# A graph network, a mixer and a sparse expert layer in one kernel: x in row blocks of 120 and 5, the layer-0 addition later in the table turn, tiles placed by chunk, pieces in pairs at both ends, two scatters a turn

## The chip, the core and the metric

The kernel runs on one core of a Trainium2 chip. The metric is the device time in microseconds of one execution. The engines are named as in the profile: PE (TensorE), DVE (VectorE), ACT (ScalarE), POOL (GpSimd) and SP (SyncE, which here issues the plain DMAs).

## The reference

3125 nodes with 256 features each and 50,000 edges, sorted by destination. Three blocks follow each other: a graph network of three layers, a mixer with attention of 4 heads (its sum goes to the same residual), and eight experts of which each node takes its best two.

```python
xn = layernorm(x)
h = xn
for l in range(3):
    agg = segment_sum(h[src], dst, 3125)
    z = (1 + eps[l]) * h + agg
    m = relu(z @ W1[l] + b1[l]) @ W2[l] + b2[l]
    h = relu(layer_norm(m + h, gamma[l], beta[l]))
qkv = xn @ w_qkv + b_qkv                      # 4 heads of 64
attn = softmax(einsum('bhnd,bhne->bhde', k * scale, v))
y = xn + einsum('bhde,bhne->bhnd', attn, q)
mix = y + gelu(layernorm(y) @ w_fc1 + b_fc1) @ w_fc2 + b_fc2
x = x + h + mix
tokens = layernorm(x)
p = softmax(tokens @ router_w.T)              # best 2 of 8, weights scaled to sum 1
out = x + tokens + sum_e combine[:, e] * (gelu(tokens @ w1[e] + b1[e]) @ w2[e] + b2[e])
```

## The kernel before

The nodes are 25 tiles (NT) of 125 rows (P), and seven chunks (NC) of four tiles, the last of one. A feature block is 128 of the 256 features (KD = 2). The program is written by hand for each engine: every engine runs its own list of instructions in order, and semaphores tie the lists together. Schedules that belong together are written as loops over the same `turn`, so that a number in a table moves work on all engines at once. The stages follow each other in this order.

**Start.** SP loads x with six DMAs (`load_x`, line 435), each a block of tiles as [125 rows, tiles, 256], then the weights. For each tile DVE computes the layer norm (`stats` L1031, `norm` L1039, `aggr`), ACT the copy in 8 bits (`high`), DVE its remainder (`low`, L1043, four tiles behind), and PE transposes and multiplies (L613, L616). PE takes 25 tiles before the weights are folded.

**Folding of the weights.** DVE and PE hand small matrices to and fro (DVE L1066 to L1103). Between them DVE counts edges: `count_below(n)` does n of 24 operations L1060, each of which counts the edges whose destination lies below a tile's first node. The counts give where in the edge list each tile's window starts.

**Mixer.** One tile after another through PE L681, L689, L699, L707. The rest of the counts runs in the tiles 2 to 7 of this loop; at tile 8 (T_WIN) DVE computes the window starts (L1110 to L1128), and SP loads the windows of edges.

**Table turns.** For each tile a dense table source by destination is built from the edge list, as one-hot products. Turn `turn` handles `sources` of a tile, `places` of the tile two turns back in seven groups g (DVE L1254, the last by L1258 and L1260), PE `count` (L742), ACT `evict` (L1691), PE `first_sums` (L759) with layer 0's aggregation. From turn 9 on layer 0's tiles run in the same turns, one a turn: PE mlp1 (L800), ACT relu1 (L1702), a turn later PE mlp2 (L814), DVE `pre_ln` (L1290 adds the residual, L1294 and L1295 are its statistics), POOL the reciprocal root (L1823, L1824, L1903), ACT `normed` (L1707), POOL L1905 and L1906, ACT `relu2` (L1713, L1715), and PE `h_T` (L826) with ACT `z_next` (L1720).

**Layers 1 and 2.** The aggregation of a chunk is eight dense pieces `dense` (L783), one for each feature block f and part a of four: 12 or 14 matmuls of 500 columns. The table PIECES lists them, one a turn; DENSE is their number, 56, and AT[l] the turn at which layer l begins (0, 29, 85). When a chunk's fourth part is done, DVE adds (`add_sums`, L1281). FIRST[l][t] is the turn of mlp1 for tile t: in layers 1 and 2 AT[l] + 12 to AT[l] + 15 for the first four, then AT[l] + 8 + 2t, a tile in every second turn. `due(l, turn)` gives the tiles of a turn. In layer 1, turn AT[1] + 24 has `judge`, whose value PE multiplies at L936. Layer 2 adds the residual and the tokens' norm (DVE L1348 to L1358), the router (PE L842, L853), and for the tiles of a finished group `choose` (DVE L1368 to L1380), PE L863 to L867 and `place` (DVE L1390 to L1412).

**Scatters.** POOL writes the rows of the first 14 tiles to their experts' areas, 28 indirect DMAs (L1941), from turn 126 on: three a turn for seven turns, then one a turn.

**Units.** 64 units of 128 rows of one expert each: PE L878, L888, L899. UNIT_AT = 142 is their first turn, TURNS = 148 the number of turns. The combined rows go out through SP.

## Time and profile before

| | |
|---|---|
| median of 3 runs | 1261.14 us (1259.33 to 1263.57) |
| profiled execution | 1259.05 us, span 1257.2 us |
| mean granted PE clock | 0.913 |
| busy: PE, DVE, ACT, POOL | 1041.6, 660.3, 360.0, 482.6 us |
| instructions | 20782 |

The span is the part of the execution that the profiler sees. The predicted sum is made against the profiled execution. The chain of waits in the page is followed back from the last instruction, so its stretches add up to the span; the shares of busy time do not.

### The profile page before, as it was taken

The page shows a single profiled execution, that of the slowest core. Times are in us where ns is not written, and L with a number is a line of the kernel's source. Part 1 is how long each engine was busy: PE and PEld are TensorE (multiplying, and loading weights), DVE is VectorE, ACT ScalarE, POOL GpSimd, SP SyncE. Part 2 cuts the span into 40 slices and gives each one's busy share as a digit, 9 for nine tenths or more (in the row PEclk, how much of TensorE's full clock was granted, in tenths as well). Part 3 has the DMA queues.
Part 4 walks back from the last instruction along what each step waited for, and adds up shares of the span by engine and source line. Part 5 has one row for each costly group of instructions (what it writes and reads, how often), then busy time and mean ns, then how long its engine had stood idle before and what let it go on. Part 6 is the DMA issues. An engine that isn't in the chain of part 4 may idle for free.

```text
span 1257.2 us, 20782 instructions
## 1 busy us (share of the span) xinstructions
PE 1041.6 (83%) x7252; PEld 792.2 (63%) x7252; DVE 660.3 (53%) x1553; ACT 360.0 (29%) x1077; POOL 482.6 (38%) x724
## 2 busy tenths in 40 slices
PE   3879999968988888897899998999997656999840
PEld 2738999946777777784465555555554455888730
DVE  2766222389988888622474333235555334556633
ACT  1403333224444545522021122112110112444410
POOL 2428554000133433334242223223224752685735
PEclk9858999967999999999899999999998876899985
DMA  4410110071000000020000000400000213555634
GB/s 126 136 58 2 13 44 21 22 243 46 2 1 2 1 2 1 1 89 22 22 1 1 1 1 1 121 10 1 2 1 16 60 52 108 160 155 154 182 110 130
DMA packets 71601, 66.60 MB, mean 53 GB/s; under 512 B 26498, under 2 KB 67806, under 8 KB 71319
## 3 DMA queue, kind: packets, MB, share of 16 engines
q1 hardware_dynamic: 58695, 52.30, 13.7%
q0 software_dynamic: 12800, 12.92, 4.1%
q8 instruction: 62, 1.02, 0.3%
q14 instruction: 44, 0.36, 0.1%
HBM read 40.70 MB, written 32.78 MB: 58 GB/s over the span
## 4 chain that ended last, share of the span: by engine, by line
PE 65%; DVE 15%; POOL 8%; issue 5%; DMA 3%; ACT 2%; SPq 1%; POOLq 0%; DVEq 0%
PE bank L783 14%; PE bank L759 10%; PE bank L699 5%; PE bank L814 5%; PE bank L707 5%; PE bank L888 5%; PE bank L899 4%; PE bank L800 3%; PE bank L742 3%; POOL small L1824 2%; POOL xs_rows L1941 2%; DVE tokens L1254 2%; DVE work L1290 2%; DVE small L1294 2%; PE bank L681 2%
## 5 line engine op out<-in xcount | busy, mean ns | idle before, releaser
L1823 POOL TENSOR_SCALAR small<-small 125x1 f32<-125x1 f32 x150 | 43.6, 291 | 507.2 <-DVE small L1295 393.9
L759 PE MATMUL bank<-arena,HsA 125*128 125x250 fp8e4 (+1 forms) x1300 | 161.8, 266 | 0.0
L783 PE MATMUL bank<-arena 125*128 125x500 fp8e4 (+1 forms) x700 | 148.0, 364 | 0.0
L783 PE MATMUL bank<-arena,HsA 125*128 125x500 fp8e4 (+1 forms) x700 | 147.3, 365 | 0.0
L1691 ACT ACTIVATE arena<-bank 125x500 fp8e4<-125x500 f32 (+1 forms) x175 | 94.9, 546 | 121.0 <-PE bank L742 120.8
L759 PEld LDWEIGHTS bank<-arena,HsA 125*128 125x128 f16 x1300 | 116.3, 97 | 11.0
L783 PEld LDWEIGHTS bank<-arena,HsA 125*128 125x128 f16 x700 | 67.5, 104 | 67.6 <-issue 6.6
L783 PEld LDWEIGHTS bank<-arena 125*128 125x128 f16 x700 | 66.6, 100 | 67.7 <-issue 7.5
L1290 DVE TENSOR_TENSOR work<-bank,rows_area 125x256 f32<-125x256 f32 x75 | 31.9, 425 | 144.9 <-PE bank L814 143.6
L1254 DVE TENSOR_TENSOR tokens<-tokens 128x1024 f16<-128x1024 f16 x150 | 104.3, 721 | 3.3 <-PE bank L742 3.1
L1713 ACT ACTIVATE rows_area<-work 125x256 f32<-125x256 f32 x75 | 31.3, 417 | 253.6 <-DVE work L1302 230.3
L742 PE MATMUL bank<-tokens 128*128 128x125 f16 x625 | 67.6, 229 | 42.6 <-DVE tokens L1254 42.4
L1824 POOL TENSOR_TENSOR small<-small 125x1 f32<-125x1 f32 x150 | 94.3, 629 | 12.5
L814 PE MATMUL bank<-work 128*125 128x256 f32 x300 | 84.4, 406 | 5.8 <-ACT work L1702 5.8
L1958 POOL DMA_INDIRECT arena<-ys_rows,work x50 | 65.3, 1305 | 48.0 <-issue 42.3
L800 PEld LDWEIGHTS bank<-zT,work 128*128 128x128 f32 x600 | 79.4, 198 | 6.1
L888 PE MATMUL bank<-arena 128*128 128x128 f32 x512 | 73.4, 289 | 11.4 <-ACT arena L1740 7.3
L800 PE MATMUL bank<-zT,work 128*128 128x125 f32 x600 | 82.2, 281 | 0.0
L742 PEld LDWEIGHTS bank<-tokens 128*128 128x128 f16 x625 | 45.7, 102 | 56.3 <-DVE tokens L1254 53.2
L888 PEld LDWEIGHTS bank<-arena 128*128 128x128 f32 x512 | 65.3, 200 | 17.7 <-ACT arena L1740 9.6
L1941 POOL DMA_INDIRECT xs_rows<-tokens,work x50 | 64.6, 1291 | 30.6 <-issue 27.4
L699 PEld LDWEIGHTS bank<-arena 128*128 128x128 f32 x600 | 72.2, 195 | 1.6
(250 smaller groups left out, 1807.6 us busy)
## 6 DMA issues: line engine op xcount, KB each, us to landing
arena<-xs_rows SPq DMA_DIRECT2D x64, 128.0 KB, 3.1
ys_rows<-arena SPq DMA_DIRECT2D x64, 128.0 KB, 3.1
xs_rows<-in_x SPq DMA_DIRECT2D x2, 3125.0 KB, 21.1
arena<-in_L_ffn_w SPq DMA_DIRECT2D x16, 256.0 KB, 3.4
h_rows<-rows_area SPq DMA_DIRECT2D x5, 625.0 KB
acc_rows<-tokens SPq DMA_DIRECT2D x5, 625.0 KB
tokens<-acc_rows SPq DMA_DIRECT2D x5, 625.0 KB
out_x<-rows_area SPq DMA_DIRECT2D x25, 125.0 KB
```

What stands on the lines that cost most here:

```text
L699: i = mm(o, lhsT=fc1[:, k, m * 128:(m + 1) * 128], rhs=hmT[:, t % 2, k, :], start=(k == 0), stop=(k == KD - 1))
L742: i = mm(bank[2 + n % 2][:, tile_cols(ii)], lhsT=oh[:, n % 2, ii, :], rhs=oh[:, n % 2, 4 + ii, 0:P], start=True, stop=True)
L759: ins = mm(bank[4 + f][:, 0:w * P], lhsT=HsA[:, i, part, f * 128:(f + 1) * 128], rhs=table[:, at:at + w, i, :], start=(i == 0 and part == ...
L783: ins = mm(bank[b][:, 0:w * P], lhsT=hs_of(l)[:, i, part, f * 128:(f + 1) * 128], rhs=table[:, 4 * c:4 * c + w, i, :], start=(i == 0 and p ...
L800: i = mm(bank[6][:, tile_cols(m)], lhsT=W1[:, k, m * 128:(m + 1) * 128], rhs=zT[:, k, tile_cols(t)], start=(k == 0), stop=(k == KD - 1))
L814: i = mm(bank[7][0:P, 0:D], lhsT=tTs[:, n % 2, k, :], rhs=W2[:, k, :], start=(k == 0), stop=(k == KD - 1))
L888: i = mm(bank[1 + q % 2][:, m * 128:(m + 1) * 128], lhsT=wcur[:, q % 3, k * D + m * 128:k * D + (m + 1) * 128], rhs=xT[:, q % 2, k, :], st ...
L1254: v.tensor_tensor(oh[:, n % 2, :, :].rearrange("p c (n w) -> p c n w", w=2), pairs(Vd[:, j % 2, 8 * g:8 * g + 8, :], 64), in_pairs(iota1, ...
L1691: a.activation(table[:, j, 4 * g:4 * g + w, :].rearrange("p i d -> p (i d)"), bank[2 + n % 2][0:P, 0:w * P], ACT.Copy, scale=0.125, satura ...
L1824: return g.tensor_tensor(r, e, half[0:P, :], ALU.pow)
L1941: g.indirect_dma_start(out=xs_drams[n], out_offset=bass.IndirectOffsetOnAxis(ap=pos[:, k, t:t + 1], axis=0), in_=tok[:, t, :], in_offset=N ...
L1958: g.indirect_dma_start(out=yg[:, t % 4, k, :], out_offset=None, in_=ys_drams[n], in_offset=bass.IndirectOffsetOnAxis(ap=pos[:, k, t:t + 1] ...
```

## The change

Five things change. x comes in twelve DMAs instead of six, rows 0 to 119 and rows 120 to 124 of each block, and the load of the edge list's destinations stands ahead of tiles 8 and following, split the same way. In the table turn the layer-0 addition and its statistics (`pre_ln`) follow places 3 and 4 instead of preceding them, and ACT's `normed` stands after the eviction of group 5 instead of 4. The edge counts move ahead: sixteen and then eight in the folding stage, none in the mixer, so that T_WIN is 2, and `low` moves from the norm loop into the mixer's. Layers 1 and 2 take 48 turns instead of 56: the first four and the last four entries of PIECES have two pieces, the second of which is issued behind mlp2 and `pre_ln` of layers 1 and 2; and tiles begin in runs of four as soon as their chunk has been summed (the first eight in one run). The layers begin at turns 31 and 79, the units at 129. The scatters are two a turn.

```diff
-        DENSE = 8 * NC
-        AT = [0, NT + 4, NT + 4 + DENSE]
-        FIRST = [[t + 9 for t in range(NT)]] + [[AT[l] + (12 + t if t < 4 else 8 + 2 * t) for t in range(NT)] for l in (1, 2)]
-        UNIT_AT = AT[2] + DENSE + 1
+        DENSE = 8 * NC - 8
+        AT = [0, NT + 6, NT + 6 + DENSE]
+        FIRST = [[t + 9 for t in range(NT)]] + [[AT[l] + (8 + t if t < 8 else min(4 + 8 * (t // 4) + t % 4, DENSE))
+                                                 for t in range(NT)] for l in (1, 2)]
+        UNIT_AT = AT[2] + DENSE + 2
...
-        PIECES = [(c, f, a) for h in range(2) for c in range(2) for f in range(KD) for a in (2 * h, 2 * h + 1)]
-        PIECES += [(c, f, a) for c in range(2, NC) for f in range(KD) for a in range(4)]
+        PIECES = [[(c, f, 0), (c, f, 1)] for c in range(2) for f in range(KD)]
+        PIECES += [[(c, f, a)] for c in range(2) for f in range(KD) for a in (2, 3)]
+        PIECES += [[(c, f, a)] for c in range(2, NC - 1) for f in range(KD) for a in range(4)]
+        PIECES += [[(NC - 1, f, a), (NC - 1, f, a + 1)] for f in range(KD) for a in (0, 2)]
...
-        T_WIN = 8
+        T_WIN = 2
+        WIDE = 120
...
-                sp.dma_start(x_all[:, first:first + count, :],
-                             x[first * P:(first + count) * P, :].rearrange("(t p) d -> p t d", p=P)).then_inc(x_ld[nth], 16)
+                rows = x[first * P:(first + count) * P, :].rearrange("(t p) d -> p t d", p=P)
+                for r in (slice(0, WIDE), slice(WIDE, P)):
+                    sp.dma_start(x_all[r, first:first + count, :], rows[r, :, :]).then_inc(x_ld[nth], 16)
...
-                for l in (1, 2):
-                    if 0 <= turn - AT[l] < DENSE:
-                        dense(l, turn - AT[l])
+                pieces = pieces_due(turn)
+                for l, piece in pieces[:1]:
+                    dense(l, piece)
...
                         mlp2(l, t)
+                for l, piece in pieces[1:]:
+                    dense(l, piece)
...
-                for fn, lag in ((stats, 0), (norm, 2), (aggr, 0), (low, 4)):
+                for fn, lag in ((stats, 0), (norm, 2), (aggr, 0)):
...
-            count_below(8)
+            count_below(16)
...
-            count_below(2)
+            count_below(8)
...
-            count_below(4)
...
-                if 2 <= t < T_WIN:
-                    count_below((NT - 1 - next_tile[0]) // (T_WIN - t) + 1)
...
-                for t in due(0, turn - 1):
-                    pre_ln(0, t)
                 if 0 <= t0 < NT:
                     places(t0, 3)
                 if 0 <= t0 < NT:
                     places(t0, 4)
+                for t in due(0, turn - 1):
+                    pre_ln(0, t)
...
-                    if g == 4:
+                    if g == 5:
                         for t in due(0, turn - 1):
                             normed(t)
...
-                some_scatters(3 if turn < SHORT else 1, turn)
+                some_scatters(2, turn)
```

What this does to the engines' lists, at three places. First DVE, around the addition in a table turn. Before (L1290 the addition, L1244 `ranks`, L1254 the pieces of `places`):

```order
L1254 TENSOR_TENSOR tokens<-tokens 128x1024 [waits b_tab]
L1244 TENSOR_TENSOR tokens<-tokens 128x2176 [waits b_v,b_rkd]
L1290 TENSOR_TENSOR work<-bank,rows_area 125x256 [waits l_h,l_hi,l_hb,l_m2]
L1294 BN_STATS small<-work 125x6 [waits l_mv,l_pre]
L1295 BN_AGGR small<-small 125x2 [waits v_own]
L1254 TENSOR_TENSOR tokens<-tokens 128x1024 [waits b_tab] x3
L1258 TENSOR_TENSOR tokens<-tokens 128x128 [waits b_tab]
L1260 TENSOR_TENSOR tokens<-tokens 128x128
```

And after, with the same lines ten further down (L1264, L1254, L1300, L1304, L1305, L1268, L1270):

```order
L1264 TENSOR_TENSOR tokens<-tokens 128x1024 [waits b_tab]
L1254 TENSOR_TENSOR tokens<-tokens 128x2176 [waits b_v,b_rkd]
L1264 TENSOR_TENSOR tokens<-tokens 128x1024 [waits b_tab] x2
L1300 TENSOR_TENSOR work<-bank,rows_area 125x256 [waits l_h,l_hi,l_hb,l_m2]
L1304 BN_STATS small<-work 125x6 [waits l_mv,l_pre]
L1305 BN_AGGR small<-small 125x2 [waits v_own]
L1264 TENSOR_TENSOR tokens<-tokens 128x1024 [waits b_tab]
L1268 TENSOR_TENSOR tokens<-tokens 128x128 [waits b_tab]
L1270 TENSOR_TENSOR tokens<-tokens 128x128
```

Two pieces of `places` now stand ahead of the addition that waits for mlp2 (l_m2).

Second PE, at the end of layer 0 and before the first mlp1 of layer 1. Before (L783 are dense pieces, L800 mlp1, L814 mlp2, L826 `h_T`; a piece has 12 or 14 matmuls):

```order
L826 MATMUL bank<-ident,rows_area 128x125 x2
L783 MATMUL bank<-arena 128x500 x14
L800 MATMUL bank<-zT,work 128x125 x4
L814 MATMUL bank<-work 125x256 x2
L826 MATMUL bank<-ident,rows_area 128x125 x2
L783 MATMUL bank<-arena 128x500 x12
L826 MATMUL bank<-ident,rows_area 128x125 x2
L783 MATMUL bank<-arena 128x500 x86
```

After (L794 the pieces, L811 mlp1, L825 mlp2, L837 `h_T`):

```order
L837 MATMUL bank<-ident,rows_area 128x125 x2
L794 MATMUL bank<-arena 128x500 x26
L811 MATMUL bank<-zT,work 128x125 x4
L825 MATMUL bank<-work 125x256 x2
L837 MATMUL bank<-ident,rows_area 128x125 x2
L794 MATMUL bank<-arena 128x500 x26
L837 MATMUL bank<-ident,rows_area 128x125 x2
L794 MATMUL bank<-arena 128x500 x60
```

Two pieces, 26 matmuls, stand in a turn of layer 0's last tiles instead of one, and the run behind the last of them has five pieces instead of seven.

Third POOL, at the first scatters. Before (L1941 a scatter, L1823 and L1824 the pair for a reciprocal root, L1891 `hb`, the residual with its bias):

```order
L1933 TENSOR_TENSOR small<-small 125x14
L1823 TENSOR_SCALAR small<-small 125x1
L1824 TENSOR_TENSOR small<-small 125x1
L1891 TENSOR_TENSOR rows_area<-rows_area,work 125x256
L1941 DMA xs_rows<-tokens,work 4480x256 x3
L1823 TENSOR_SCALAR small<-small 125x1
L1824 TENSOR_TENSOR small<-small 125x1
L1941 DMA xs_rows<-tokens,work 4480x256 x3
```

After (L1953, L1835, L1836, L1903):

```order
L1945 TENSOR_TENSOR small<-small 125x14
L1903 TENSOR_TENSOR rows_area<-rows_area,work 125x256
L1953 DMA xs_rows<-tokens,work 4480x256 x2
L1835 TENSOR_SCALAR small<-small 125x1
L1836 TENSOR_TENSOR small<-small 125x1
L1903 TENSOR_TENSOR rows_area<-rows_area,work 125x256
L1953 DMA xs_rows<-tokens,work 4480x256 x2
L1835 TENSOR_SCALAR small<-small 125x1
L1836 TENSOR_TENSOR small<-small 125x1
L1835 TENSOR_SCALAR small<-small 125x1
L1836 TENSOR_TENSOR small<-small 125x1
L1903 TENSOR_TENSOR rows_area<-rows_area,work 125x256
```

Two scatters stand together instead of three, and the turns of a run of tiles have two pairs each.

## Rows read from the trace of the kernel before

**Rows 1.** Page, part 1: busy us, share, count.

```profile
PE 1041.6 (83%) x7252; PEld 792.2 (63%) x7252; DVE 660.3 (53%) x1553; ACT 360.0 (29%) x1077; POOL 482.6 (38%) x724
```

**Rows 2.** Chain that ended last, 0 to 60: start, us, what.

```profile
14.30 18.87 DMA tokens<-in_x
...
43.28 0.21 PE bank L613 x2
...
44.37 0.21 PE bank L613 x2
...
57.49 0.77 DVE arena L1066 x2
```

**Rows 3.** Windows: span, busy per engine (count), PEclk, DMA share, GB/s.

```profile
8.00:11.00 3.00, 1.57 (x5) 1.41 (x6) 1.32 (x5) 1.62 (x3) 1.65 (x4) 1.00 0.34 120
...
31.00:34.00 3.00, 0.01 (x1) 0.01 (x1) 0.81 (x4) 0.03 (x1) 0.00 (x0) 0.50 1.04 296
```

**Rows 4.** Timeline of DVE, 69.5 to 86: start, us, instruction [idle <-releaser].

```profile
70.19 0.76 DVE L1080 COPY arena<-bank 128x256 f32<-128x256 f32 x2 [1.74 <-PE bank L645]
...
75.24 0.93 DVE L1087 TENSOR_REDUCE arena<-bank 64x1 f32<-64x64 f32 x4 [2.87 <-PE bank L652]
...
80.50 0.58 DVE L1060 SCALAR_TENSOR_TENSOR arena<-arena 125x400 f32<-125x400 f32 x1
...
81.12 0.58 DVE L1060 SCALAR_TENSOR_TENSOR arena<-arena 125x400 f32<-125x400 f32 x1
```

**Rows 5.** Windows, one turn of the table stage (columns as rows 3).

```profile
407.42:419.33 11.91, 10.13 (x111) 8.88 (x111) 9.90 (x22) 5.92 (x16) 4.47 (x6) 1.00 0.01 1
```

**Rows 6.** Groups by line, 336.2:545: xcount | busy, mean ns | idle.

```profile
L742 PE MATMUL bank<-tokens 128*128 128x125 f16 x438 | 45.1, 219 | 31.9 <-DVE tokens L1254 31.9
...
L1707 ACT ACTIVATE work<-work,small 125x256 f32<-125x256 f32 x18 | 10.6, 590 | 0.0
...
L1290 DVE TENSOR_TENSOR work<-bank,rows_area 125x256 f32<-125x256 f32 x18 | 7.6, 425 | 30.7 <-PE bank L814 30.7
```

**Rows 7.** Timeline of all engines, 413 to 420.

```profile
414.54 0.61 ACT L1702 ACTIVATE work<-bank,small 128x125 f32<-128x125 f32 x2
...
418.26 1.03 PE L814 MATMUL bank<-work 128*125 128x256 f32 x4
```

**Rows 8.** Timeline of PE, 571 to 638: the end of layer 0.

```profile
579.42 1.13 PE L814 MATMUL bank<-work 128*125 128x256 f32 x4 [1.97 <-ACT work L1702]
...
581.46 2.71 PE L783 MATMUL bank<-arena 125*128 125x500 fp8e4 x12
...
587.46 1.13 PE L814 MATMUL bank<-work 128*125 128x256 f32 x4 [2.40 <-ACT work L1702]
...
604.06 0.65 PE L826 MATMUL bank<-ident,rows_area 125*128 125x125 f32 x2 [3.62 <-ACT zT L1720]
```

**Rows 9.** Timeline of PE in layer 1.

```profile
677.08 0.27 PE L936 MATMUL bank<-ident,small 128*1 128x128 f32 x1 [1.95 <-DVE small L1326]
...
802.50 0.43 PE L826 MATMUL bank<-ident,rows_area 125*128 125x125 f32 x2 [0.86 <-ACT rows_area L1713]
```

**Rows 10.** Windows: last chunk of layer 1, two stretches of layer 2.

```profile
765.55:790.92 25.37, 18.08 (x158) 15.76 (x157) 8.78 (x23) 6.00 (x20) 8.35 (x16) 0.87 0.00 1
829.12:959.16 130.04, 119.63 (x669) 72.61 (x668) 72.17 (x183) 22.76 (x78) 38.47 (x80) 0.96 0.00 1
959.16:1047.56 88.40, 57.56 (x338) 41.53 (x338) 32.20 (x76) 11.92 (x44) 53.63 (x68) 0.80 0.25 71
```

**Rows 11.** Timeline of PE, 940 to 960.

```profile
949.55 0.35 PE L863 MATMUL bank<-work 125*125 125x112 f16 x1 [7.14 <-DVE work L1379]
```

**Rows 12.** Groups by line of POOL, 965 to 1045 (columns as rows 6).

```profile
L1941 POOL DMA_INDIRECT xs_rows<-tokens,work x28 | 35.5, 1268 | 13.0 <-issue 13.0
L1824 POOL TENSOR_TENSOR small<-small 125x1 f32<-125x1 f32 x16 | 9.2, 574 | 1.3
L1891 POOL TENSOR_TENSOR rows_area<-rows_area,work 125x256 f32<-125x256 f32 x8 | 5.4, 676 | 0.0
```

29 lines of the change are left out of this document (17 added, 12 removed).

## The prediction

> **What bounds the kernel now.** I read four views in this order. The page says that TensorE (PE) is busy for 83% of the span [rows 1], so a stretch gets shorter in two ways only: PE's idle time in it goes, or work that is not PE's stops setting the pace. The chain then says where PE is not the pace. At the start the chain is a transfer: 18.87 us of waiting for x, and only behind it the run of layer-norm tiles, one in 1.09 us (43.28 to 44.37), up to 57.49, where the folding of the weights begins [rows 2]. In the windows the x loads move 120 GB/s at a DMA share of 0.34, and the loads of 128 rows behind them 296 GB/s at 1.04 [rows 3]. So x is not slow because memory is slow.
>
> Then the table stage. In one turn of 11.91 us PE is busy 10.13 and VectorE (DVE) 9.90: neither is the bound [rows 5]. The groups show a mutual wait: 18 times DVE stands before the addition L1290 for PE's mlp2 (30.7 us, 1.7 each), and L742 on PE waits for DVE's table pieces L1254, which are queued behind L1290 (31.9 us, 1.77 each) [rows 6].
>
> The timelines show the rest: the end of layer 0, where PE waits on the chain of a single tile [rows 8], the judge and the last chunk of layer 1 [rows 9, 10], the choosing of experts [rows 11] and the stretch with the scatters, where PE is busy 57.56 of 88.40 us [rows 10].
>
> **The change part by part,** against the profiled execution (1259.05 us).
>
> *Head.* The same bytes of x go out as rows 0:120 and 120:125, 12 transfers instead of 6. No row shows a 120-row load. Its rate is bounded by 120 GB/s (no change) and 296 GB/s [rows 3]. I take the upper end, because the 125-row loads leave two thirds of the DMA share free. 3.2 MB then take 10.8 us, not 27, and PE finds every tile ready. The Trainium skill says this in "DMA: Bandwidth & Descriptors", section "Why a DMA increments its semaphore by 16 and not by 1": a transfer uses the largest number of engines up to 16 that divides its slowest dimension, so 125 rows get 5 and 120 rows 15. The trace agrees with the 5 (a share of 0.34 is 5.4 of 16); with 15 the estimate would be 360 GB/s and 9 us for x.
> With x early, PE walks through 25 tiles at 1.09 us = 27.2 us from about 10.5 us on (its first tiles already run in the window at 8 to 11 [rows 3]): the end is near 38 instead of 57.49, **-19.5**. DVE's share of a tile shrinks, since `low` leaves this loop.
> The counting of the edges moves up. One count is 0.62 us (80.50 to 81.12). Sixteen instead of eight stand before the copy L1080, which waits 1.74 now: 8 x 0.62 - 1.74 = +3.2. Eight instead of two stand before L1087, which waits 2.87: 6 x 0.62 - 2.87 = +0.9. [rows 4] The counts that ran between the first mix tiles are gone, but the window starts come at tile 2 instead of 8 into a fill where DVE paces PE: I take +0.7 net. If DVE's cover there were gone altogether, the three rows of starts and the 25 moved `low` would cost about 5. Sum of the head: -19.5 + 3.2 + 0.9 + 0.7 = **-14.7** (bounds: 0 gained on x gives +4.8; 10 to 18 gained if x is fast).
>
> *Table turns.* L1290 to L1295 move behind places 3 and 4, two pieces of DVE work (0.7 us each) later; the mlp2 they need ends 1.7 us after DVE arrives now [rows 6], so DVE hardly waits, and L742 gets its pieces sooner. Below, the turn is bounded by PE's 10.13; above by 11.91 [rows 5]. ACT's `normed` (0.59 us [rows 6]) now follows the eviction of group 5 and stands in front of the last one, and it starts the chain to relu1. I put the turn at PE's 10.13 and that 0.59, 10.8 with rounding. Sixteen such turns: 16 x (11.9 - 10.8) = **-17.6** (bounds 0 and 28).
>
> *Between layer 0 and 1.* Thirteen pieces (2.7 us each [rows 8]) stand ahead of the first mlp1 of layer 1 before and after. Two leave turns 29 and 30, whose PE is filled with table work (-2.7 to -5.4), two leave the run at the end (-5.4), and four go into turns 31 to 34. There a turn lasts 8.04 us (579.42 to 587.46), of which PE waits 1.97 to 2.40 for ACT's relu1, and before L826 of the last tile 3.62 [rows 8]. A second piece of 2.7 lengthens each of three turns by 1.15 (the rest falls into the wait; PE's own sum is 1.13 + 0.67 + 0.4 + 5.4 + 1.05 + relu1's 0.6 = 9.2), and the fourth is covered by the 3.62: +3.5. Sum -4.6 to -7.3; slow clock after the idle time may go too. I take **-7**.
>
> *Layer 1.* The pieces of the last chunk (125 columns) come two a turn: its eight turns, 25.37 us with PE busy 18.08 [rows 10], become four. I put these at 4 us each: -9.4. Against it: tiles now come four turns in a row and then four turns without, and where a run ends PE meets a wait like the 0.86 before L826; of the kind that stands once a chunk now (0.3) there is one already. Six chunks x 0.6 = +3.5. The judge at turn 24 has the additions of the previous run in front of it on DVE; its wait of 1.95 [rows 9] can grow to about 5.7: +3.8. Sum **-2** (-9 to +5).
>
> *Layer 2 and scatters.* From the first mlp1 to the first turn of scatters are 130.04 us now [rows 10], in 29 turns; after the change 28: -2.8 for a piece. The 7.14 us before L863 [rows 11] arise because `choose` (twelve short operations on DVE) stands behind a tile's addition and norm; in the new order the turn of `choose` is one without an addition: I leave 1.2, -5.9 (bounds 0 and -7.1). With the wait goes the slow clock behind it: this stretch has a granted clock of 0.96 [rows 10], some 5 us in 120, of which I take half: -2.4. Waits at the end of each run of tiles: +2.5. So -8.6.
> From there to unit 0 it is 88.40 us with PE busy 57.56 [rows 10]. Here POOL is the bound. One scatter with its gaps takes (35.5 + 13.0)/28 = 1.73 us, 28 of them 48.5 [rows 12], and in the new order about 19 pairs of L1823/L1824 (0.87 us) and nine L1891 (0.68 [rows 12]) stand between them, 22.6: the last scatter comes 71 us after the first turn of scatters, unit 0 seven later, as now. 88.4 - 78 = -10.4. Sum **-19** (-8 to -28). Two a turn instead of three let POOL's rsqrt steps through, for which DVE waits.
>
> *Units and tail.* Not touched but for starting earlier: 0, bounds 3 either way.
>
> Sum: -14.7 - 17.6 - 7 - 2 - 19 = -60.3. 1259.05 - 60.3 = 1198.8 profiled. The median of the runs is 2.1 us above the profiled time: 1200. The terms' roundings mostly lean to the careful side, so I write **1199**.
>
> **The rivals.**
> *The table turn stays.* ACT takes over the wait: `normed` behind group 5 delays POOL's normalising and the relu by an eviction or two, and PE waits for relu1 instead. For it speaks that four engines hand one tile around in each turn; against it that relu1 is done by 415.15 and mlp2 starts at 418.26, 3.1 us of slack [rows 7]. Then 2 of the 17.6 come: 1199 + 15 = 1214. Chance 0.15.
> *x stays slow,* since the extra transfers cost issue time on SP or 120 rows move no faster. For it: each load's issue blocks SP, and no row shows another result. Against it: the free DMA share [rows 3]. The head becomes +4.8: 1199 + 19.5 = 1218. Chance 0.07. The part then does not do what it says.
> *The scatters give it back:* with tiles in runs, POOL has several pairs per scatter, PE and DVE wait for L1824 as before, and 88.4 stays: 1199 + 10, 1209; with the waits at the run ends twice as dear as I put them 1215. Chance 0.15.
> *More than the sum:* the turn falls to 10.2 (-27) and POOL's gaps shrink (-5): 1184. Chance 0.18.
> *Slower than before.* One mechanism: in the table turn the tile's chain closes into a loop. DVE's L1290 comes later, ACT's `normed` later still behind group 5, relu1 later than mlp2 wants it. Each us by which relu1 comes after its slack of 3.1 [rows 7] is a us in each of 16 turns. Everything else sums to -43, so the turn must reach 11.9 + 43/16 = 14.6 us before the whole is slower: relu1 would have to come 5.8 us later. The two moves add 1.3 and about 1.1. At a turn of 15.5 the time would be 1259 - 43 + 58 = 1274. Chance 0.02.
>
> **How the numbers follow.** The forecast has 0.43 (1190 to 1208). The range that holds 8 in 10 goes from the larger gain to the two rivals of the smaller: 1177 to 1221. A change of under 0.3% (3.8 us) could not be told from none. It needs about 57 of the 60 us to fail, several terms at once: 0.02. Faster 0.95, slower 0.03.
>
> **What will show it.** The x loads: a window with over 240 GB/s before 15 us, and L1066 near 38. Table stage: L1300 without its wait for L825, spacing of 10.8. End of layer 0: turns of 9.2 with L794 x26. Layer 1: the wait before the judge's matmul, 2 to 6 us. Layer 2: the wait before L874 near 1, 28 scatters within 71 us, and unit 0's first matmul near 987. The prediction is wrong if ACT or POOL shows as the releaser in front of L825 in the table turns, if L1066 stays past 50, or if PE's idle time before L853 in the scatter stage is as long as before.

## The result

The changed kernel takes 1199.99 us (median of 4 runs, 1197.18 to 1200.76) against 1261.74 us (1259.33 to 1263.57): ratio 0.9501, interval 0.9462 to 0.9539. The profiled execution is 1200.74 us with a span of 1199.0, 58.3 less than before. The forecast was 1199. So near a hit needs a closer look: of its five terms (the sixth, for units and tail, was 0) one was right, two were too large and two too small.

The page of the changed kernel gives PE 8.7 us less busy time in a span 58.2 us shorter [rows 1]: nearly all of the gain is idle time; the matmuls are the same 7252, and the 8.7 us go with a higher mean granted clock (0.920 against 0.913).

```profile
PE 1032.9 (86%) x7252; PEld 780.6 (65%) x7252; DVE 660.9 (55%) x1553; ACT 366.2 (31%) x1077; POOL 481.1 (40%) x724
```

I compare the two traces by where the same instruction starts (all from the timelines; line numbers of the changed kernel are higher by 10 to 13):

| start of | before | changed | difference | forecast up to here |
|---|---|---|---|---|
| L1066 / L1079, first copy of the folding | 57.49 | 43.27 | -14.2 | -19.5 |
| L1103 / L1115, its last copy | 85.02 | 75.39 | -9.6 | -15.4 |
| L1290 / L1300, first layer-0 addition | 336.22 | 327.61 | -8.6 | -14.7 |
| L1244 / L1254, last table source | 511.18 | 483.93 | -27.3 | -32.3 |
| addition of layer 1, tile 0 | 629.64 | 588.82 | -40.8 | -39.3 |
| addition of layer 2, tile 0 | 833.63 | 784.39 | -49.2 | -41.3 |
| L878 / L889, unit 0 | 1047.56 | 993.24 | -54.3 | -60.3 |
| last gather | 1247.33 | 1189.24 | -58.1 | -60.3 |

The chain of the start: x is still what PE waits for, but 11.94 us and not 18.87 [rows 2].

```profile
8.15 11.94 DMA tokens<-in_x
...
43.27 0.77 DVE arena L1079 x2
```

All of x is there at 20.1 us and not at 33.2. The extra transfers cost SP no issue time: its six x loads took 19.37 us before, and the twelve of the experiment x_split below, which changes nothing but these loads, 8.25.

```profile
1.29 19.37 SPq L435 DMA_DIRECT2D tokens<-in_x  x6
```

```profile
1.28 8.25 SPq L437 DMA_DIRECT2D tokens<-in_x  x12
```

The windows, columns as in [rows 3]. The first three answer to [rows 3]: the share is full now, and at that share the loads of x move 222 to 265 GB/s, below the 296 of the window before in which the weights' loads ran beside the last of x, and the 379 of the weights here (window 20 to 23). PE, busy for 1.41 of the 3 us from 14 on, then stands still until 20.92. The fourth is the folding, 32.1 us at a clock of 0.57. The fifth is ten table turns, from the 6th to the 16th addition: 10.57 us each, PE busy for 103.12 and DVE for 101.32 of 105.71 [rows 5]. The sixth is layer 1, the last two answer to [rows 10].

```profile
11.00:14.00 3.00, 3.00 (x19) 2.61 (x18) 1.64 (x7) 1.88 (x6) 2.69 (x7) 1.00 1.06 222
14.00:17.00 3.00, 1.41 (x8) 0.87 (x6) 0.00 (x0) 0.55 (x2) 0.00 (x0) 1.00 1.12 240
17.00:20.00 3.00, 0.00 (x0) 0.00 (x0) 0.00 (x0) 0.00 (x0) 0.00 (x0) 1.00 1.04 265
43.27:75.39 32.12, 21.50 (x78) 12.93 (x78) 21.38 (x71) 1.60 (x8) 0.00 (x0) 0.57 0.22 69
380.63:486.34 105.71, 103.12 (x1106) 87.04 (x1104) 101.32 (x208) 59.10 (x160) 43.96 (x60) 1.00 0.01 2
588.82:784.39 195.57, 186.07 (x1053) 111.92 (x1052) 78.70 (x194) 41.34 (x125) 56.03 (x104) 0.98 0.08 22
779.88:903.53 123.65, 114.23 (x638) 70.01 (x636) 65.49 (x164) 24.93 (x79) 40.43 (x81) 0.98 0.00 1
903.53:993.24 89.71, 62.81 (x370) 41.91 (x369) 40.40 (x107) 13.59 (x43) 56.26 (x72) 0.80 0.25 69
```

The groups that answer to [rows 6]. Both halves of the mutual wait are gone: 31.9 us before L742 have become 4.0, 30.7 before the addition 5.8.

```profile
L753 PE MATMUL bank<-tokens 128*128 128x125 f16 x438 | 45.4, 220 | 4.0 <-DVE tokens L1264 2.9 <-ACT arena L1703 0.3
...
L1300 DVE TENSOR_TENSOR work<-bank,rows_area 125x256 f32<-125x256 f32 x19 | 8.0, 418 | 5.8 <-PE bank L825 5.8
```

DVE in the folding, to be held against [rows 4]. Neither the copy nor the reduction has a wait before it now: DVE comes to both from its counts.

```profile
59.25 0.76 DVE L1093 COPY arena<-bank 128x256 f32<-128x256 f32 x2
...
65.17 0.93 DVE L1100 TENSOR_REDUCE arena<-bank 64x1 f32<-64x64 f32 x4
```

PE at the end of layer 0 [rows 8]. The turns with two pieces are 9.3 us (554.33 to 563.65), as forecast, but for the first, which takes 10.9, and the matmul L837 behind the last waits for nothing.

```profile
547.03 5.69 PE L794 MATMUL bank<-arena 125*128 125x500 fp8e4 x26
...
563.65 1.13 PE L825 MATMUL bank<-work 128*125 128x256 f32 x4 [0.71 <-ACT work L1714]
...
565.69 5.69 PE L794 MATMUL bank<-arena 125*128 125x500 fp8e4 x26
571.32 0.40 PE L837 MATMUL bank<-ident,rows_area 125*128 125x125 f32 x2
```

PE in layer 1 [rows 9]: the judge's wait is 6.21 us (forecast 5.7), and a run of tiles ends with 0.95.

```profile
658.23 0.37 PE L949 MATMUL bank<-ident,small 128*1 128x128 f32 x1 [6.21 <-DVE small L1336]
...
693.05 0.43 PE L837 MATMUL bank<-ident,rows_area 125*128 125x125 f32 x2 [0.95 <-ACT rows_area L1725]
```

PE in layer 2 [rows 11]: the choosing costs 1.16 us, not 7.14 (forecast 1.2). But each run of tiles now has waits such as 0.81 and 0.47, and before unit 0, where PE had no wait, stand 8.80 us for a transfer that follows the last scatter.

```profile
894.24 0.43 PE L853 MATMUL bank<-ident,tokens 125*128 125x125 f32 x2 [0.81 <-DVE tokens L1368]
895.15 0.60 PE L864 MATMUL bank<-small,work 128*125 128x8 f32 x4 [0.47 <-ACT work L1739]
...
900.76 0.26 PE L874 MATMUL bank<-work 125*125 125x112 f16 x1 [1.16 <-DVE work L1389]
...
903.53 4.84 PE L794 MATMUL bank<-arena,HsA 125*128 125x500 fp8e4 x12
...
993.24 0.69 PE L889 MATMUL bank<-ident,arena 128*128 128x128 f32 x2 [8.80 <-DMA arena<-xs_rows]
```

What the shorter wait was worth shows up to that matmul, L863 before and L874 now. From the first mlp1 of layer 2 it comes after 120.43 us before and 120.88 now (columns as in [rows 3]):

```profile
829.12:949.55 120.43, 110.02 (x615) 66.31 (x613) 66.83 (x162) 22.61 (x77) 35.12 (x77) 0.99 0.00 1
```

```profile
779.88:900.76 120.88, 111.46 (x609) 67.24 (x608) 65.46 (x164) 24.93 (x79) 37.77 (x79) 0.99 0.00 1
```

PE's idle time in the two is 10.4 and 9.4 us. Of the 6.0 that left the matmul of the choosing, 4.9 have come back in front of the router: 5.4 us before L853 where 3.3 stood before L842, and 2.8 before L864 where nothing stood. In the stretch with the scatters the waits for the pairs before the same matmul fell from 30.8 us to 16.7; before:

```profile
L842 PE MATMUL bank<-ident,tokens 125*128 125x125 f32 x18 | 5.1, 375 | 30.8 <-DVE tokens L1358 30.8
```

DVE and POOL there: `place` (the cast at 911.88 is its last step for the positions) is queued behind an addition that waits 7.62 us for its dense piece, so the first scatter goes at 913.11, 9.6 us after PE began that turn. In the kernel before it went 6.7 us after (965.89 against 959.16).

```profile
908.41 0.74 DVE L1291 SCALAR_TENSOR_TENSOR zT<-zT,small,bank 128x500 f32<-128x500 f32 x1 [7.62 <-PE bank L794]
...
911.88 0.18 DVE L1412 CAST work<-work 125x28 int32<-125x28 f32 x1
```

```profile
913.11 1.46 POOL L1953 DMA_INDIRECT xs_rows<-tokens,work  x1 [9.03 <-issue]
...
986.72 1.19 POOL L1953 DMA_INDIRECT xs_rows<-tokens,work  x1 [3.32 <-issue]
```

### The profile page after: what moved, and what is told of

Same layout as the page of the kernel before. It is cut to its first block, busy times and chain, and to the rows that moved or that the text cites. A ratio compares the mean times of both kernels' runs of the same rounds, so it can differ in the third digit from the quotient of the medians.

```text
span 1199.0 us, 20810 instructions
## 1 busy us (share of the span) xinstructions
PE 1032.9 (86%) x7252; PEld 780.6 (65%) x7252; DVE 660.9 (55%) x1553; ACT 366.2 (31%) x1077; POOL 481.1 (40%) x724
## 3 DMA queue, kind: packets, MB, share of 16 engines
q1 hardware_dynamic: 58800, 52.30, 14.7%
## 4 chain that ended last, share of the span: by engine, by line
PE 58%; DVE 16%; POOL 11%; issue 7%; ACT 4%; DMA 3%; SPq 1%; POOLq 0%; DVEq 0%; ACTq 0%
PE bank L794 17%; PE bank L710 6%; PE bank L718 5%; PE bank L899 5%; PE bank L910 5%; PE bank L825 4%; PE bank L770 3%; POOL small L1836 3%; PE bank L811 3%; DVE tokens L1264 2%; PE bank L692 2%; POOL arena L1970 2%; POOL small L1835 2%; DVE work L1300 2%; PE bank L627 1%
## 5 line engine op out<-in xcount | busy, mean ns | idle before, releaser
L1835 POOL TENSOR_SCALAR small<-small 125x1 f32<-125x1 f32 x150 | 43.9, 293 | 430.1 <-DVE small L1305 364.2
L794 PE MATMUL bank<-arena,HsA 125*128 125x500 fp8e4 (+1 forms) x700 | 147.7, 364 | 0.0
L794 PE MATMUL bank<-arena 125*128 125x500 fp8e4 (+1 forms) x700 | 142.8, 357 | 0.0
L794 PEld LDWEIGHTS bank<-arena,HsA 125*128 125x128 f16 x700 | 66.3, 102 | 65.9 <-issue 7.9
L1264 DVE TENSOR_TENSOR tokens<-tokens 128x1024 f16<-128x1024 f16 x150 | 107.3, 731 | 3.3 <-PE bank L753 3.0
L794 PEld LDWEIGHTS bank<-arena 125*128 125x128 f16 x700 | 64.6, 98 | 66.0 <-issue 4.3
L1836 POOL TENSOR_TENSOR small<-small 125x1 f32<-125x1 f32 x150 | 93.8, 625 | 12.5
L1300 DVE TENSOR_TENSOR work<-bank,rows_area 125x256 f32<-125x256 f32 x75 | 31.7, 423 | 119.1 <-PE bank L825 114.5
L1714 ACT ACTIVATE work<-bank,small 128x125 f32<-128x125 f32 x150 | 46.4, 362 | 164.3 <-PE bank L811 164.3
L825 PE MATMUL bank<-work 128*125 128x256 f32 x300 | 80.0, 389 | 3.8 <-ACT work L1714 3.7
L811 PE MATMUL bank<-zT,work 128*128 128x125 f32 x600 | 80.3, 277 | 0.0
L1953 POOL DMA_INDIRECT xs_rows<-tokens,work x50 | 63.6, 1271 | 40.1 <-issue 37.7
L811 PEld LDWEIGHTS bank<-zT,work 128*128 128x128 f32 x600 | 77.1, 193 | 3.8
L899 PEld LDWEIGHTS bank<-arena 128*128 128x128 f32 x512 | 64.4, 197 | 19.5 <-ACT arena L1752 10.8
L1670 ACT ACTIVATE arena<-bank,arena 128x125 f32<-128x125 f32 x150 | 41.1, 374 | 103.8 <-PE bank L710 103.8
```

The source lines that it names most:

```text
L794: ins = mm(bank[b][:, 0:w * P], lhsT=hs_of(l)[:, i, part, f * 128:(f + 1) * 128], rhs=table[:, 4 * c:4 * c + w, i, :], start=(i == 0 and p ...
L811: i = mm(bank[6][:, tile_cols(m)], lhsT=W1[:, k, m * 128:(m + 1) * 128], rhs=zT[:, k, tile_cols(t)], start=(k == 0), stop=(k == KD - 1))
L825: i = mm(bank[7][0:P, 0:D], lhsT=tTs[:, n % 2, k, :], rhs=W2[:, k, :], start=(k == 0), stop=(k == KD - 1))
L899: i = mm(bank[1 + q % 2][:, m * 128:(m + 1) * 128], lhsT=wcur[:, q % 3, k * D + m * 128:k * D + (m + 1) * 128], rhs=xT[:, q % 2, k, :], st ...
L1264: v.tensor_tensor(oh[:, n % 2, :, :].rearrange("p c (n w) -> p c n w", w=2), pairs(Vd[:, j % 2, 8 * g:8 * g + 8, :], 64), in_pairs(iota1, ...
L1835: mark(g.tensor_scalar(e, m, EPS, None, ALU.add))
```

## The experiments

In the later runs the kernel before took 1251 to 1280 us. Each timing is a ratio to it with its interval; where a part of some 5 us is at stake I go by the places in the profiled executions, up to unit 0, which lie within 2.6 us of the changed kernel's where nothing was changed ahead of them. There is one such execution of each kernel. The first layer-0 addition lies between 326.3 and 329.8 us in the seven executions with the changed kernel's head, and the stretch from the end of the folding to it lasts 250.3 to 253.3 us in all fourteen, so differences of up to 3 us in the head say little. From layer 2's first addition to unit 0, x_own_sems and head_best, which change nothing there, differ from the changed kernel by 0.6 and 1.0 us. One long copy behind unit 0 is told in the last section.

**x_split: the kernel before with the x loads alone.**

```diff
-                sp.dma_start(x_all[:, first:first + count, :],
-                             x[first * P:(first + count) * P, :].rearrange("(t p) d -> p t d", p=P)).then_inc(x_ld[nth], 16)
+                rows = x[first * P:(first + count) * P, :].rearrange("(t p) d -> p t d", p=P)
+                for r in (slice(0, 120), slice(120, P)):
+                    sp.dma_start(x_all[r, first:first + count, :], rows[r, :, :]).then_inc(x_ld[nth], 16)
...
-                dve.wait_ge(x_ld[0 if t == 0 else 1 if t < 3 else 2 if t < 8 else 3], 16 if t < 8 else 48)
+                dve.wait_ge(x_ld[0 if t == 0 else 1 if t < 3 else 2 if t < 8 else 3], 32 if t < 8 else 96)
```

> The kernel before, with only the x loads split into rows 0:120 and 120:125 (12 transfers). Theory: the whole gain of the head comes from this and its size is what the changed kernel shows, L1066 at about 43.5 instead of 57.49, so 1261.7 - 14 = 1247 to 1249. Rival: without the earlier load of the destinations and with low still in the norm loop, DVE or the later weights hold the first tiles back; then L1066 is past 47 and the time above 1252.

1245.08 us (1237.67 to 1261.19), ratio 0.9795 (0.9696 to 0.9894). The chain has 12.35 us for x instead of 18.87, and the folding begins at 42.63, 14.9 earlier:

```profile
7.15 12.35 DMA tokens<-in_x
...
42.63 0.76 DVE L1067 COPY arena<-bank 128x257 f32<-128x257 f32 x2 [0.17 <-PE bank L617]
```

Here `low` is still in the norm loop, and the 14 us are there all the same. The first layer-0 addition comes at 323.61, 12.6 earlier: all of the head's gain is this edit, and the rest of the head's edits takes 4.0 away again (327.61 in the changed kernel; 2.7 to 6.1 by the seven executions with this head).

**x_own_sems: the changed kernel with a semaphore for each block.**

```diff
-        x_ld, xn_st = sems("x_ld", 4), sem("xn_st")
+        x_ld, xn_st = sems("x_ld", 6), sem("xn_st")
...
-            load_x(14, 6, 3)
-            load_x(20, 5, 3)
+            load_x(14, 6, 4)
+            load_x(20, 5, 5)
...
-                dve.wait_ge(x_ld[0 if t == 0 else 1 if t < 3 else 2 if t < 8 else 3], 32 if t < 8 else 96)
+                dve.wait_ge(x_ld[0 if t == 0 else 1 if t < 3 else 2 if t < 8 else 3 if t < 14 else 4 if t < 20 else 5], 32)
```

> The changed kernel with a semaphore of its own for each of the three last blocks of x, so that tile 8 waits for tiles 8 to 13 and not for all of x. Theory: the 5.5 us by which the head's gain fell short of 19.5 are this wait (PE idle from about 15 to 21, the last of x in at 20.1), not the rate of the loads; L1079 then comes at about 38 and the time is 1194 to 1195. Rival: the rate sets it; the block of tiles 8 to 13 lands only shortly before the last, and at most 2 us are won (1198 to 1200).

1199.12 us (1191.03 to 1208.77), ratio 0.9478 (0.9369 to 0.9586); profiled execution 1191.03. The folding begins at 37.26, 6.0 earlier than in the changed kernel:

```profile
37.26 0.76 DVE L1079 COPY arena<-bank 128x257 f32<-128x257 f32 x2 [6.94 <-PE bank L627]
...
68.81 0.42 DVE L1115 COPY arena<-bank 125x256 f32<-125x256 f32 x1 [0.79 <-PE bank L679]
```

The theory holds: what was missing of the 19.5 is the wait of tile 8 for all of x. The first layer-0 addition is 7.4 earlier (320.19), and unit 0 8.3 (984.95). By the ratios alone this is not shown to be faster; by the places it is.

**add_later and add_norm_later: the kernel before with the two moves in the table turn.** First `pre_ln` alone, then `normed` too.

```diff
-                for t in due(0, turn - 1):
-                    pre_ln(0, t)
                 if 0 <= t0 < NT:
                     places(t0, 3)
                 if 0 <= t0 < NT:
                     places(t0, 4)
+                for t in due(0, turn - 1):
+                    pre_ln(0, t)
```

```diff
-                    if g == 4:
+                    if g == 5:
                         for t in due(0, turn - 1):
                             normed(t)
```

> The kernel before, with the layer-0 addition (pre_ln) behind places 3 and 4, and ACT's normed left behind the eviction of group 4. Theory: the mutual wait of DVE and PE is all there was, so the table turn falls from 11.9 to 10.7 here too: 1261.7 - 18 = 1242 to 1245. Rival: normed at group 4 now stands before DVE's and POOL's results are there and blocks the evictions; the turn stays above 11.3 and the time above 1251.

> The kernel before, with pre_ln behind places 3 and 4 and normed behind the eviction of group 5: the table-turn part of the change alone. Both theories: turn 10.65 as in the changed kernel, 1261.7 - 19 to - 23 = 1239 to 1243, three more us than sixteen turns give since the two or three turns behind the last table source gain too.

add_later 1244.69 us (1234.58 to 1255.35; the runs spread too far for a ratio), add_norm_later 1245.94 (1240.45 to 1253.71), ratio 0.9816 (0.971 to 0.9923). Ten turns of each:

```profile
389.84:495.56 105.72, 103.13 (x1106) 87.03 (x1103) 101.33 (x208) 57.99 (x160) 43.96 (x60) 1.00 0.01 2
```

```profile
388.79:494.51 105.72, 103.12 (x1105) 87.02 (x1103) 101.34 (x208) 59.10 (x160) 43.97 (x60) 1.00 0.01 2
```

Both have 10.57 us a turn, as has the changed kernel. So the place of `normed` is worth nothing in the table turns, and the rival that it must stand behind group 5 falls. From the first layer-0 addition to the last table source the gain is 18.6 in the changed kernel and 18.6 and 18.6 in these two (493.15 - 336.81 and 492.10 - 335.76 against 511.18 - 336.22): the whole term is the move of the addition. So are the 5.5 us of the turns behind: from the last table source to tile 18's addition it is 34.7 us before, and 29.2 in both runs and in the changed kernel.

These two runs show something else. From tile 24's addition to layer 1's first, add_later takes 30.18 us and add_norm_later 32.75, with the same 128 matmuls and the same wait of 3.61 before the last L826. PE is busy for 26.0 us at a granted clock of 1.00 in the one and for 28.6 at 0.90 in the other; the kernel before has 28.6 at 0.90. The slow clock costs 2.6 us there, and it did not come each time that PE waited.

**counts_early: the kernel before with the counts, `low` and T_WIN of the change.**

```diff
-                for fn, lag in ((stats, 0), (norm, 2), (aggr, 0), (low, 4)):
+                for fn, lag in ((stats, 0), (norm, 2), (aggr, 0)):
...
-            count_below(8)
+            count_below(16)
...
-            count_below(2)
+            count_below(8)
...
-            count_below(4)
...
-        T_WIN = 8
+        T_WIN = 2
```

> The kernel before, with the edge counts (16 and 8), low in the mixer loop and T_WIN 2, and nothing else of the change. Theory: this part costs time alone: L1080 3.2 us later, L1087 0.9 more, the first mixer tile 4.0 to 4.6 us later than before, and the table stage begins 3.5 to 4.5 us later: 1265 to 1267 where before has 1261.7. Rival: low out of the norm loop lets that stage end sooner by 1 us or more, or the fill of the mixer wins back 2 us and more without the counts between its tiles; then the table stage is at most 2 us later.

1267.63 us (1259.21 to 1282.99), ratio 1.0061 (1.0018 to 1.0104). By the ratio this is 0.6% slower, and the places show where: the folding lasts 32.1 us instead of 27.5, the first layer-0 addition comes 5.8 later although the norm loop ends 0.6 earlier. Of these, the 4.5 in the folding are clear of the spread named above; what comes on top is not. The windows of the folding, here and in the kernel before:

```profile
56.91:88.98 32.07, 20.89 (x78) 12.45 (x78) 21.38 (x71) 1.60 (x8) 0.00 (x0) 0.58 0.25 79
```

```profile
57.49:85.02 27.53, 19.91 (x78) 12.10 (x78) 15.47 (x52) 1.60 (x8) 0.00 (x0) 0.63 0.28 90
```

**place_first: the changed kernel with `place` ahead of `add_sums`.**

```diff
+                for t in due(2, turn - 6):
+                    if group_end(t) is not None:
+                        place(group_end(t))
                 pieces = pieces_due(turn)
                 for l, piece in pieces[:1]:
                     add_sums(l, piece)
...
-                for t in due(2, turn - 6):
-                    if group_end(t) is not None:
-                        place(group_end(t))
```

> The changed kernel with place (DVE) ahead of that turn's add_sums. Theory: the scatters start 8 us late because place stands behind an addition that waits 7.62 us for its dense piece on PE; POOL is the bound up to unit 0, so L1953 starts at about 905 instead of 913, PE's wait of 8.8 before unit 0's first matmul falls to 1 to 3, and the time by 5 to 7 us: 1193 to 1195. Rival: the start of the scatters is not the bound; the waits of DVE for POOL's pairs grow instead, and at most 1.5 us are won.

1201.05 us (1199.15 to 1214.8), ratio 0.9576 (0.9479 to 0.9674). The rival holds. This execution is 2.0 us late where it is still the same kernel (786.41 against 784.39); without these, the first scatter comes 5.3 us earlier and the last and unit 0 only 0.4 and 0.9, no more than where nothing was changed. POOL:

```profile
909.78 1.46 POOL L1953 DMA_INDIRECT xs_rows<-tokens,work  x1 [3.71 <-issue]
911.54 1.19 POOL L1953 DMA_INDIRECT xs_rows<-tokens,work  x1 [0.30 <-issue]
919.25 0.24 POOL L1835 TENSOR_SCALAR small<-small 125x1 f32<-125x1 f32 x1 [6.51 <-DVE small L1305]
...
988.34 1.19 POOL L1953 DMA_INDIRECT xs_rows<-tokens,work  x1 [3.21 <-issue]
```

The second turn's pair L1835, behind which its scatters are queued, waits 6.51 us for DVE's addition, and that for PE's mlp2 at 916.98. The hole has moved. My theory that the late start was the bound is wrong.

**spread2: tiles 8 to 19 of layer 2 further apart.**

```diff
+        FIRST[2][8:20] = [AT[2] + 4 + 8 * (t // 4) + (0, 1, 3, 5)[t % 4] for t in range(8, 20)]
```

> The changed kernel with the tiles 8 to 19 of layer 2 at turns 0, 1, 3 and 5 behind their chunk instead of 0, 1, 2 and 3. Theory: a run of four tiles costs layer 2 2.2 us a chunk (34.0 us for eight turns against 31.8 with a tile in each second turn), since DVE's token work and ACT's router copy come late; three chunks give 4 to 6 us: 1194 to 1196. Rival: the waits only change their place, POOL's scatters get more pairs between them later, and the time stays at 1199 to 1201.

1205.17 us (1203.71 to 1207.52), ratio 0.9583 (0.953 to 0.9636), no faster than the changed kernel and 5 us above its median. PE:

```profile
867.57 0.43 PE L854 MATMUL bank<-ident,tokens 125*128 125x125 f32 x2 [0.75 <-DVE tokens L1369]
...
881.09 0.44 PE L854 MATMUL bank<-ident,tokens 125*128 125x125 f32 x2 [1.55 <-DVE tokens L1369]
...
901.26 0.35 PE L875 MATMUL bank<-work 125*125 125x112 f16 x1 [6.83 <-DVE work L1390]
```

The waits of the runs did fall, but the tile 15 now has its addition in the turn of `choose`, and 6.83 us are back before the router's ranks (1.16 in the changed kernel, 7.14 before). L875 comes 3.1 later, counted from layer 2's first addition (119.5 against 116.4 us): 5.7 lost and 2.6 won. So an addition in the turn of `choose` makes the wait of [rows 11], in both directions; but the wait is not what the stretch costs, for with 6.83 and with 7.14 L875 and L863 come 119.5 and 115.9 us after that addition, and with 1.16 it is 116.4. **place_spread2**, both edits together:

> Both of the two edits above. Theory: they add up up to the scatters and the first unit, 9 to 12 us: 1188 to 1191. Rival: POOL's clump of 73 us, the same in both, eats the second: no better than the better of the two alone.

1213.15 us (1208.66 to 1224.22), ratio 0.9628 (0.9556 to 0.9701). From layer 2's first addition to unit 0: 213.8 us, against 208.9 in the changed kernel and 214.9 with spread2. The rival held: together they are no better than place_first alone, which has 208.0.

**single_end: the last chunk's pieces one a turn again.**

```diff
-        DENSE = 8 * NC - 8
+        DENSE = 8 * NC - 4
...
-        PIECES += [[(NC - 1, f, a), (NC - 1, f, a + 1)] for f in range(KD) for a in (0, 2)]
+        PIECES += [[(NC - 1, f, a)] for f in range(KD) for a in range(4)]
```

> The changed kernel with the last chunk's eight pieces of 125 columns one a turn again, in both layers (52 turns a layer). Theory: a turn with so short a piece costs the chain's latency, not PE's work; four turns more cost 4 us in layer 1, where PE waits before L837 again, and 2 to 6 in layer 2: 1206 to 1210. Rival: since the last tiles start earlier than before in both, the turns are covered and the time is within 2 us of the changed kernel's.

1211.68 us (1207.0 to 1223.11), ratio 0.9648 (0.9551 to 0.9744). Layer 1 is 9.6 us longer (from its first addition to layer 2's: 205.2 against 195.6), layer 2 up to unit 0 1.8 (210.7 against 208.9). Of the 9.6 us 5.7 are idle time of PE and 3.9 a longer busy time at the same 1053 matmuls. PE's waits for the chain of a tile come back, three of them in 8 us:

```profile
741.83 0.43 PE L837 MATMUL bank<-ident,rows_area 125*128 125x125 f32 x2 [1.22 <-ACT rows_area L1725]
...
745.97 0.43 PE L837 MATMUL bank<-ident,rows_area 125*128 125x125 f32 x2 [2.00 <-ACT rows_area L1725]
...
749.39 0.68 PE L837 MATMUL bank<-ident,rows_area 125*128 125x125 f32 x2 [2.31 <-ACT rows_area L1725]
```

**scatter3 and place_scatter3: three scatters a turn, without and with the earlier `place`.**

```diff
-                some_scatters(2, turn)
+                some_scatters(3, turn)
```

> The changed kernel with three scatters a turn instead of two. Theory: PE's wait of 8.8 us before unit 0's first matmul is POOL being tied to the turns: with three a turn the 28 scatters take ten turns of 14, their total POOL work (about 70 us with the pairs) stays, but from the tenth turn on POOL is free and the last scatter comes 8 to 12 us earlier against unit 0; PE and DVE then wait more for POOL's pairs within these turns (16.6 before L853 becomes 22 to 26), so that the end moves by -3 to +1: 1196 to 1201. Rival: two a turn is what gave layer 2 its gain, and three a turn costs 5 us and more: 1205 or above.

> Three scatters a turn and place ahead of add_sums. With place alone the third scatter came no earlier (8.3 us of nothing on POOL behind the second, whose next pair waits for PE). Theory: a third scatter fits into this hole, and each turn behind it is free sooner: against scatter3 alone 2 to 4 us, 1193 to 1198. Rival: the hole only moves and the pace of the turns stays that of the pairs: within 1 us of scatter3.

1203.8 us (1200.99 to 1206.18), ratio 0.9559 (0.9506 to 0.9611), and 1203.83 (1202.71 to 1217.11), ratio 0.9561 (0.9515 to 0.9607). Counted from layer 2's first addition, the last scatter comes 15.5 us earlier with three a turn and unit 0 2.0 us later (210.9 against 208.9; with the earlier `place` 211.2). PE's waits before L853 between 900 and 1000, first the changed kernel, then scatter3:

```profile
L853 PE MATMUL bank<-ident,tokens 125*128 125x125 f32 x18 | 5.1, 375 | 16.7 <-DVE tokens L1368 16.6
```

```profile
L853 PE MATMUL bank<-ident,tokens 125*128 125x125 f32 x20 | 5.0, 337 | 27.7 <-DVE tokens L1368 27.7
```

16.7 us of waiting for the pairs and 8.8 for the last scatter's landing, or 27.7 for the pairs alone: the sum is 2.2 us larger, and unit 0 comes 2.0 later. The scatters and the pairs share one engine, and in these orders what PE does not pay at the pairs it pays at unit 0.

**head_best: own semaphores, and counts, `low` and T_WIN where they were before.** The diff is that of x_own_sems and the reverse of counts_early.

> The changed kernel with a semaphore for each of the last three blocks of x, and with the counts, low and T_WIN where they were before. Theory: both are worth what they showed alone, 6.0 us for the semaphores at L1079's start (7.4 at the first pre_ln) and 4 to 5.8 for the counts, so the first pre_ln comes at 315 to 318 instead of 327.6 and the time is 1187 to 1191, against 1200 for the changed kernel. Rival: with x early the counts are no longer covered in the mixer's fill, or low holds the norm loop at 1.3 us a tile; then the first pre_ln is at 320 or later, no better than with the semaphores alone.

1192.61 us (1188.37 to 1208.7, 7 runs), ratio 0.9455 (0.9399 to 0.9512): the lowest median of all, though its interval overlaps that of the changed kernel. The first layer-0 addition is at 320.72, no earlier than with the semaphores alone (320.19). The rival's place is right, but the folding shows another cause than its two:

```profile
37.99:68.47 30.48, 22.87 (x78) 14.29 (x78) 15.46 (x51) 1.60 (x8) 0.00 (x0) 0.55 0.31 98
```

```profile
53.14 0.76 DVE L1093 COPY arena<-bank 128x256 f32<-128x256 f32 x2 [2.76 <-PE bank L656]
...
58.19 0.93 DVE L1100 TENSOR_REDUCE arena<-bank 64x1 f32<-64x64 f32 x4 [2.87 <-PE bank L663]
```

It lasts 30.5 us at a granted clock of 0.55, where the kernel before had 27.5 at 0.63. With fewer counts DVE is ready early, but L1093 now waits 2.76 us for PE (1.74 before). So of the 4.6 us that the counts cost against a folding at 0.63, 3 are lost here to a folding at 0.55, and the two gains do not add. x_split is between, 29.2 us at 0.58. That it is the early x that lowers the clock is not shown: with the counts of the change the clock was 0.58 with x late (counts_early), and 0.57 and 0.62 with x early (the changed kernel, x_own_sems).

## Why the forecast came out

The last step of its arithmetic is loose: 1198.8 and the 2.1 us between median and profiled time make 1200.9 and not 1200, and the 1199 was a choice below both. Term by term:

- **x loads.** The mechanism was right: 125-row transfers used a third of the DMA share, 120 rows all of it. The size of the term, -19.5, was wrong as the sentence "PE finds every tile ready" was: it measured -14.2. x_own_sems shows the cause, the wait of tile 8 for the whole of x; with that gone it is -20.2. The rate was 222 to 265 GB/s in the windows from 11 to 20 us, not 296. The rule of the Trainium skill ("DMA: Bandwidth & Descriptors", "Why a DMA increments its semaphore by 16 and not by 1") agrees with the share in direction, which went from 0.34 to 1.03 and more; whether 15 engines work or 16, a share above 1 does not tell. The estimate of 360 GB/s that I made from it does not hold, for a full share moved 222 to 265 GB/s of these rows.
- **Counts.** Forecast +4.1 in the folding, measured +4.6; behind it +1.0 for the forecast +0.7, less than the 3 us by which that stretch varies. counts_early shows +4.5 and 6.3 up to the first layer-0 addition. There was nothing on the other side of this edit: it costs about 4 us beside the split alone (x_split), and nothing that can be seen either way once x has its own semaphores (head_best). The head as a whole was forecast -14.7 and is -8.6.
- **Table turns.** -17.6 forecast, -18.6 measured up to the last table source. The turn of 10.8 was right for a wrong reason: its 0.59 for `normed` is not there (add_later). PE is busy for 97.5% of the turn, with 10.31 us of busy time and not the 10.13 of the turn with waits in it. DVE is busy for 95.8%, so the new turn is near what either of them needs, and no run tells which of them holds it.
- **End of layer 0.** -7 forecast, -13.6 measured. The double turns cost what they should: from tile 20's addition to tile 24's it is 3.7 us longer, for a forecast +3.5. The turns that lost a piece gave what they should too: from tile 18's addition to tile 20's the difference goes from -32.7 to -35.7, 3.0 us. Missed were the turns behind the last table source, which still have `places` and an addition and gain 5.5 us (-27.3 to -32.7; add_later has them too), and part of the run behind the last tile: from tile 24's addition to layer 1's first it is 23.9 us instead of 32.7, where two pieces fewer (5.4) and the covered wait (3.62 less 2.7) explain 6.3; the other 2.5 go with the clock, 0.90 in this stretch before and 1.00 now, as add_later and add_norm_later show with 2.6.
- **Layer 1.** -2 forecast, -8.4 measured. The judge's wait came as forecast (6.21). The last chunk was worth more: from its first short piece to the next layer's first piece it is 13.2 us (728.53 to 741.74) where it was 25.4, -12.1 for a forecast -9.4; single_end gives 9.6 back. Up to that piece the layer is 3.8 longer (139.7 against 135.9) where +7.3 was forecast; 4.3 of it are the judge's wait, so the runs of tiles, which I had at +3.5, cost nothing: PE's waits in the whole layer are 9.5 us and were 12.4. PE's busy time fell from 191.5 to 186.1 at the same work, its clock rose from 0.97 to 0.98.
- **Layer 2.** -19 forecast, -5.1 measured: the step that failed. Up to the turn of the first scatters it looks nearly right, 123.7 us where 130.0 - 8.6 = 121.4 was forecast. But the turn now begins with less work behind it: 638 matmuls and 114.2 us of busy time, where it was 669 and 119.6. PE's idle time up to there fell by 1.0 us only. The wait before the choosing did fall to 1.2, yet L874 comes no earlier than L863 did, and the clock behind it, from which I took half a gain, is as slow as before (0.72 over the 12.35 us up to the first scatter, and 0.76 over 16.34).

  From there to unit 0 I had 78 and it took 89.7 (88.4 before), with 5.3 us more of PE's work and 3.9 less of its idle time. The sum "the last scatter comes 71 us after the first turn of scatters", and unit 0 seven later, took POOL as the bound and the scatters as starting with the turn. The trace of the kernel before would have shown that this is no gain: there the first scatter starts 6.7 us into the turn, the 28 span 72.5 us (965.89 to 1038.36) and unit 0 follows 9.2 after the last starts, which makes the 88.4. Now they begin 9.6 late, span 73.6 and unit 0 follows after 6.5.

  Starting them earlier (place_first) or packing them (scatter3) does not bring unit 0 nearer. In the 73.6 are three gaps of 3.3, 1.5 and 3.3 us, before the 10th, the 19th and the 28th scatter, in which POOL waits for nothing that the profile shows. What is left is the pace of its 14 turns, in which POOL has the pairs to do as well and PE waits for what DVE makes of them, at a granted clock of 0.80; that is argued from the waits, not shown by a run. The forecast named this rival, "the scatters give it back", and gave it 0.15; its stage came (89.7), though not its reason, for the waits for the pairs did fall, from 30.8 to 16.7 us. Which single wait sets the pace is left open: of five versions one has unit 0 0.9 us earlier, which is within the spread, and four moved it back, by 2.0 to 6.1.
- **Units and tail.** 0 forecast, -3.8 measured; no experiment was made on it. The executions without the long copy of the last section agree: from unit 0 to the last gather 200 to 203 us in the orders that start from the kernel before, 193 to 196 in those that start from the changed one. The cause is open.

The errors are +6.1, -1.0, -6.6, -6.4, +13.9 and -3.8 us, in the order of the terms, and their sum is 2.2. That the time came out to 2 us is luck: they cancel. The mechanisms were right in the head, the table turns and the judge; in the choosing the wait fell as forecast, but the time did not. A range of 44 us was not too wide for terms that were off by up to 14.

## What to carry to other kernels

When two engines wait for each other in a loop, ask which instruction stands needlessly in front of the one that the other engine wants: two pieces of DVE work put ahead of one waiting addition gave 1.3 us in each turn. A wait that has gone from one instruction is not yet a gain: count from a fixed instruction ahead of it to one behind it with the same work between, or it may only have moved. A transfer that uses a third of the DMA share is worth looking at before anything is overlapped with it, and a semaphore shared by three blocks makes the first wait for the last. Where the queue of one engine is both a bound and a releaser, as POOL here, a count of its work gives the span of that work but not the time of the stage: follow what its early part releases.
